# Projections and the first heads of attention: another order of DMAs, another place for the first score chunks, and one wait of ScalarE moved

**Profile.** How to read it: one execution, slowest core, us unless ns; L and a number is a source line. 1 busy time by engine, 2 the same in 40 slices (tenths; PEclk the granted TensorE clock), 3 DMA queues, 4 the chain that set the end, 5 groups by cost and what they waited for, 6 DMA issues and landing times. The chain is left out here.

```text
span 3008.0 us, 66231 instructions
## 1 busy us (share of the span) xinstructions
PE 2902.7 (97%) x27008; PEld 1266.9 (42%) x27008; DVE 2647.6 (88%) x2644; ACT 2399.2 (80%) x4488; POOL 481.8 (16%) x494
## 2 busy tenths in 40 slices
PE   8877999999999999999999999999999999999997
PEld 5533333333334333433344343333334333335665
DVE  1167899999999999999999999999999999984776
ACT  2215899998999999999999999999999888895443
POOL 2101111111111111111111111111111111003443
PEclk9988999999999999999999999999999999999999
DMA  6473433333332333223333333333333233223441
GB/s 200 158 251 124 111 98 99 99 99 98 98 97 93 96 97 96 90 94 95 96 94 95 96 96 99 99 99 99 99 97 97 92 97 97 85 65 125 135 124 57
DMA packets 203572, 318.48 MB, mean 106 GB/s; under 512 B 24400, under 2 KB 135632, under 8 KB 194800
## 3 DMA queue, kind: packets, MB, share of 16 engines
q1 hardware_dynamic: 203280, 314.40, 33.5%
HBM read 203.69 MB, written 110.10 MB: 104 GB/s over the span
## 5 line engine op out<-in xcount | busy, mean ns | idle before, releaser
L639 DVE TENSOR_REDUCE b_chunk_max<-pair 128x1 f32<-128x1024 f32 x2048 | 2416.0, 1220 | 84.2 <-PE pair L493 74.3
L604 ACT ACTIVATE b_probs<-pair 128x512 f32<-128x512 f32 x4096 | 2191.3, 596 | 269.1 <-PE pair L520 265.7
L520 PE MATMUL pair<-b_q,b_k 54*128 54x512 f32 x4096 | 1347.9, 553 | 34.2 <-issue 18.6
L532 PE MATMUL pair<-b_probs,b_v 128*32 128x256 f32 x16384 | 1297.1, 391 | 0.0
L493 PE MATMUL pair<-b_k,b_q 54*128 54x512 bf16 x4096 | 799.3, 387 | 2.0 <-DVE b_chunk_max L639 1.1
L520 PEld LDWEIGHTS pair<-b_q,b_k 54*128 54x128 f32 x4096 | 627.8, 190 | 136.9 <-ACT b_probs L604 71.6
L532 PEld LDWEIGHTS pair<-b_probs,b_v 128*32 128x32 f32 x16384 | 329.2, 108 | 556.0 <-issue 523.3
L493 PEld LDWEIGHTS pair<-b_k,b_q 54*128 54x128 bf16 x4096 | 196.6, 93 | 824.0 <-issue 783.9
L687 POOL TENSOR_TENSOR b_neg_parts<-b_neg_max,b_zeros 128x16 fp32r<-128x16 f32 x64 | 14.3, 223 | 2202.6 <-DVE b_neg_max L633 2202.6
L245 DVE TENSOR_TENSOR a_v<-pair,a_bv_rows 128x256 f32<-128x256 f32 x64 | 23.9, 419 | 138.6 <-PE pair L203 81.6
L1059 ACT ACTIVATE b_probs<-pair,c_b_col 128x512 f32<-128x512 f32 x128 | 77.5, 687 | 61.4 <-PE pair L1020 60.2
(11 more groups left out here) (54 smaller groups left out, 918.2 us busy)
## 6 DMA issues: line engine op xcount, KB each, us to landing
fine_parts<-b_fine SPq DMA_DIRECT2D x64, 512.0 KB, 14.1
b_k<-fine_parts SPq DMA_DIRECT2D x128, 256.0 KB
rows<-a_full SPq DMA_DIRECT2D x16, 1024.0 KB
v_rows<-a_v SPq DMA_DIRECT2D x4, 4096.0 KB, 15.3
b_row<-rows SPq DMA_DIRECT2D x64, 256.0 KB, 14.1
coarse_parts<-b_coarse SPq DMA_DIRECT2D x64, 256.0 KB, 10.7
b_q<-coarse_parts SPq DMA_DIRECT2D x128, 128.0 KB
b_k<-coarse_parts SPq DMA_DIRECT2D x128, 128.0 KB
```

Source lines behind the costliest of these rows:

```text
L520: nc.tensor.matmul(scores2[slot % XB], exact(k2[par][a:a + R2, t * P:(t + 1) * P]), exact(q2[par][a:a + R2, j // 2 * N:(j // 2 + 1) * N]), ...
L532: last = nc.tensor.matmul(out_ps[32 * j:32 * j + VW, half * VH:(half + 1) * VH], v2[head % 2][:, t * VW:(t + 1) * VW], probs[:, t % PR, j ...
L604: nc.scalar.activation(probs[:, t % PR, j * N:(j + 1) * N], scores2[slot_of(head, b) % XB], ACT.Exp).then_inc(slot_read, 1)
L639: nc.vector.tensor_reduce(chunk_max[head % 2][:, c:c + 1], scores1[c % 2][:, :], AX.X, ALU.max).then_inc(chunk_read, 1)
```

**Starting point.**

| what | value |
|---|---|
| time, median of 3 runs | 3009.18 us (3008.57 to 3009.19) |
| profiled execution | 3009.84 us, span 3008.0 us |
| busy in the span: PE, DVE, ACT, POOL | 97%, 88%, 80%, 16% |
| PE busy, granted clock, DMA share, 0 to 75 us | 65.95 us, 0.95, 0.61 |
| the same, 75 to 150 us | 66.71 us, 0.97, 0.47 |
| the same, 150 to 225 us | 59.08 us, 0.87, 0.72 |
| the same, 225 to 300 us | 59.22 us, 0.86, 0.40 |
| the same, 300 to 375 us | 70.27 us, 0.98, 0.41 |
| the same, 375 to 450 us | 74.52 us, 1.00, 0.32 |
| DVE busy, ACT busy, 375 to 450 us | 73.22 us, 67.63 us |

**Task.**

```python
Q = (x @ Wq + bq).reshape(B, S, H, Hd)          # K and V likewise
scores = jnp.einsum('bqhd,bkhd->bhqk', Q, K) * scale
scores = scores + _alibi_bias(S, H, x.dtype)[None]
attn = jax.nn.softmax(scores, axis=-1)
out = jnp.einsum('bhqk,bkhd->bqhd', attn, V).reshape(B, S, D)
return out @ Wo + bo
...
P = jnp.einsum('bsd,dr->bsr', x, U1)
H = jax.nn.gelu(jnp.einsum('bsr,rf->bsf', P, V1) + b1)
Q = jnp.einsum('bsf,fr->bsr', H, U2)
return jnp.einsum('bsr,rd->bsd', Q, V2) + b2
...
x = _layernorm(x + attention(x))
x = _layernorm(x + ffn(x))
```

**Patch.** Three things are done. SyncE's program for the projections is put into another order, with `store_values` of batch 0 behind the first loads for head 0, `store_rows` of batch 1 behind the first-pass loads of heads 0 and 1, the first maximum (`load_max(0)`) and the first-pass load of head 2 ahead of the stores of batch 3, and the second-pass load of head 1 ahead of the stores of batch 2. The same 40 chunks of the first pass are made in pairs at other places: behind every second Q and K tile of batches 2 and 3 and behind four V groups of batch 2, instead of behind all Q and K tiles and four V groups of batch 3; the turn of the first maximum comes behind V group 1 of batch 3 instead of group 4. ScalarE's wait for free probs, before at the start of every step, stands ahead of the last exponential of every second step, for the two steps that follow.

```diff
--- before.py
+++ after.py
@@ -254,6 +254,7 @@
 
 
 SKEW = 4
+PAIRS_IN_VALUES = {2: (0, 2, 4, 6), 3: ()}
 R1 = 3 * HD + 6
 R2 = 3 * HD + 6
 RM = R2 - 2
@@ -350,6 +351,15 @@
 
         return 2 * PR + (head * NT + t) * 2 + half + 1
 
+    def early_pair(b, tile, group):
+
+        places = [(2, i, None) for i in range(1, QK, 2)] + [(2, None, i) for i in PAIRS_IN_VALUES[2]]
+        places += [(3, i, None) for i in range(1, QK, 2)] + [(3, None, i) for i in PAIRS_IN_VALUES[3]]
+        if (b, tile, group) not in places:
+            return []
+        n = 2 * places.index((b, tile, group))
+        return [divmod(n, CH), divmod(n + 1, CH)]
+
     def run(first_phase, next_phase):
 
 
@@ -442,28 +452,33 @@
                     sp.dma_start(ramps[:, n, :, :], alibi["qk"[n] + "_fine"]).then_inc(ramps_in, 16)
                 first_phase["load_next_x"](sp, 1)
                 first_phase["store_rows"](sp, 0)
-                first_phase["store_values"](sp, 0)
-                first_phase["load_next_x"](sp, 2)
-                first_phase["store_rows"](sp, 1)
                 load_rows(0)
                 load_rows(1)
                 sp.wait_ge(ones_set, 8)
                 store_parts(0)
+                first_phase["store_values"](sp, 0)
+                load_pass1(0)
+                first_phase["load_next_x"](sp, 2)
                 load_rows(2)
-                load_pass1(0)
+                store_parts(1)
+                load_pass1(1)
+                first_phase["store_rows"](sp, 1)
                 sp.wait_ge(ramps_in, 32)
                 load_pass2(0)
-                store_parts(1)
+                store_parts(2)
                 load_rows(3)
-                load_pass1(1)
-                store_parts(2)
                 first_phase["store_values"](sp, 1)
                 first_phase["load_next_x"](sp, 3)
-                for b in range(2, B):
-                    first_phase["store_rows"](sp, b)
-                    first_phase["store_values"](sp, b)
+                load_pass2(1)
+                first_phase["store_rows"](sp, 2)
+                first_phase["store_values"](sp, 2)
                 load_max(0)
-                during(0)
+                load_pass1(2)
+                first_phase["store_rows"](sp, 3)
+                first_phase["store_values"](sp, 3)
+                load_rows(4)
+                store_parts(3)
+                load_max(1)
                 first_phase["stored_of"](sp, B - 1)
                 next_phase["load_constants"](sp)
                 for head in range(1, BH - 2):
@@ -553,20 +568,21 @@
                         block_of(head, t, 2 * half)
                         block_of(head, t, 2 * half + 1)
 
+                def chunk_pair(b, tile=None, group=None):
+
+                    for head, c in early_pair(b, tile, group):
+                        pass1_chunk(head, c)
+
                 pe.sem_inc(half_added, 2 * PR)
                 for b in range(B):
                     first_phase["transpose_x"](pe, b)
                     for i in range(QK):
                         first_phase["project_tile"](pe, b, i)
-                        if b == B - 1:
-                            pass1_chunk(0, 2 * i)
-                            pass1_chunk(0, 2 * i + 1)
+                        chunk_pair(b, tile=i)
                     for i in range(VG):
                         first_phase["project_values"](pe, b, i)
-                        if b == B - 1 and i < FIRST // 2:
-                            pass1_chunk(1, 2 * i)
-                            pass1_chunk(1, 2 * i + 1)
-                        if b == B - 1 and i == FIRST // 2:
+                        chunk_pair(b, group=i)
+                        if b == B - 1 and i == 1:
                             pe.wait_ge(ident_in, 16)
                             turn_max(0)
                 first_phase["free_banks"](pe)
@@ -596,6 +612,10 @@
 
                     act.wait_ge(max_turned, head + 1)
                     nc.scalar.copy(neg_rows[head % 2][:, :], turned_max(head)).then_inc(slot_read, 1)
+
+                def probs_free(tile):
+
+                    act.wait_ge(half_added, (tile + 1) * 2)
 
                 def exp_block(head, t, j):
 
@@ -612,14 +632,14 @@
                 copy_max(0)
                 for head in range(BH):
                     for t in range(NT):
-
-                        act.wait_ge(half_added, (head * NT + t + 1) * 2)
                         for half in range(2):
                             if t == LAG - 1 and half == 0 and head > 0:
                                 copy_out(head - 1)
                             if t * NB + 2 * half == TURN_AT and head < BH - 1:
                                 copy_max(head + 1)
                             exp_block(head, t, 2 * half)
+                            if half == 1 and t % 2 == 1:
+                                probs_free(head * NT + t + 2)
                             exp_block(head, t, 2 * half + 1)
                 next_phase["copy_turned"](act)
                 copy_out(BH - 1)
@@ -641,17 +661,19 @@
                     if c == 0 and head > 0:
                         negate(head - 1)
 
+                def chunk_pair(b, tile=None, group=None):
+
+                    for head, c in early_pair(b, tile, group):
+                        chunk(head, c)
+
                 dve.sem_inc(chunk_read, 2)
                 for b in range(B):
                     first_phase["copy_xT"](dve, nc.vector.tensor_copy, b, 0)
-                    if b == B - 1:
-                        for c in range(CH):
-                            chunk(0, c)
+                    for i in range(QK):
+                        chunk_pair(b, tile=i)
                     for i in range(VG):
                         first_phase["add_value_bias"](dve, b, i)
-                        if b == B - 1 and i < FIRST // 2:
-                            chunk(1, 2 * i)
-                            chunk(1, 2 * i + 1)
+                        chunk_pair(b, group=i)
                 for c in range(FIRST, CH):
                     chunk(1, c)
                 for head in range(2, BH):
```

**Predicted.** The prediction took TensorE to bound the kernel, busy 74.52 of 75 us in the heads. It summed 18 + 8 + 11 + 2 + 4 = 43 us to 2966 us, 8 times in 10 between 2948 and 2984 us.

**After the run.** Change in run time: -2.9%.

The kernel after takes 2921.33 us (median; 2921.06 to 2922.84), the kernel before, on the same chip, 3008.88 us: a ratio of 0.9711, 95% interval 0.9695 to 0.9728, or 87.5 us less. The profiled execution has a span of 2919.2 us.

A forecast was written before the change was run, and what follows sets the result against it.

The forecast's parts named there:

- ScalarE's wait should nearly always be met already: In the heads: moving ScalarE's wait for free probs gains little, counted as 4 us.
- visibly loses to exponentials: TensorE's visible loss in the heads, 11.8 us in 49 heads, 15 us for 64, of which 4 us were counted.
- The start, predicted at 39 us: First 260 us, before the heads: two shorter waits and less low clock, 18 + 8 + 11 + 2 us.
- the two waits: TensorE's gaps in batch 2's V groups, 23.67 us, and ahead of head 0, 14.10 us: 18 and 11 us saved.
- the clock term: Lower clock behind the gap in batch 2's V groups goes, about 8 us over the 64 us of batch 3.
- the places of the chunks: Same 40 chunks spread over batches 2 and 3: mainly keeps VectorE from pacing TensorE, no separate gain in the sum.
- The wait for V's store: Batch 2's V groups: TensorE's 23.67 us wait for the store of batch 1 shrinks by 18 us.
- the 6 us that I kept: Waiting left in batch 2's V groups, as the store stays behind first-pass loads and a later store of batch 1's rows.
- The wait ahead of head 0: 14.10 us gap ending on the maximum's load: earlier load and earlier turn of the maximum save about 11 us.
- The 2 us of low clock behind it: Behind the gap ahead of head 0: about 2 us of low clock go with the gap.
- The 8 us of lower clock in batch 3: Four matmuls at 1.98 us against 1.74 us earlier, over the 64 us of batch 3: about 8 us saved.

**Why the prediction was wrong.**

**The main cause: ScalarE's wait was priced at 4 us and is worth about 60 us.** Of the 87.5 us that the whole change saves, moving this wait alone saves two thirds: the kernel before with only the wait moved took 2947.5 us beside 3006.99 us, ratio 0.9801 (0.9784 to 0.9817), and the kernel after with only the wait put back took 2981.02 us. The forecast was 2966 us, with a low end of 2948 us; the measured time is 2921.33 us, which the kernel could not have reached without this term.

**The step that failed: "ScalarE's wait should nearly always be met already", and what TensorE "visibly loses to exponentials" as its price.** A step of a head makes four blocks of scores, numbered 0 to 3, in three banks of PSUM in turn, and ScalarE takes the exponential of each block. The wait for free probs, the buffer that takes a step's exponentials, was indeed met, but it pushed another wait out of place. An exponential with two waits carried the one that was met long ago, and the wait for its scores, which is met last, stood in an event instruction ahead of it, an instruction of 17 ns of its own that does nothing but wait. Before, exponential 0 of a step started 0.671 us after its block of scores; after, 0.612 us. That delay lies on a loop: exponential 0 frees the bank that block 3 needs, block 3 holds up TensorE's products with V and its chunk of first-pass scores, and behind these comes the next step's block 0. So it is paid in each of the 1,024 steps: a head took 38.6 us before and 37.7 us after, 0.058 us less per step. It is not the number of waits: with the wait at the new place but in every step, as many as before, the kernel took 2921.41 us. Nor is it the place as such: with the wait left at the start of the step and only written behind the wait for the scores, the kernel of before took 2948.2 us.

**Why the profile seemed to deny it.** The bound on that term was TensorE's idle time put down to exponentials, 11.8 us in 49 heads, and TensorE was taken to set the pace because it was busy 74.52 of 75 us. But it shows 74.55 of 75 us in the kernel after too, at a rate 2.4% higher, and the same small idle time, 10.9 us against 11.3 us. The ends of matmuls are modelled, and a held-up block of scores shows as a longer group, not as a gap: in the timeline of PE of the kernel before, blocks 2 and 3, of which the second waits for ScalarE, read 0.70 us together, blocks 0 and 1 read 0.58 us, and neither pair has a gap. What could be seen was ScalarE's regular 0.22 us of waiting per step, 178.1 us in 738 times in the same answer as the 11.8 us that was used. The prediction did not count it, as it took TensorE alone for the bound; yet here the two engines waited for each other once per step, in a loop, and 0.059 us less ahead of exponential 0 made the step 0.057 us shorter. The Trainium skill, in "Perfetto Trace Analysis" under "Identifying the Most-Contended Engine", calls the busy share of matmuls a bad measure of how close TensorE is to its limit, because they are pipelined; the trace agrees that it does not tell here, with 993.96 and 994.11 us of 1000 at two rates that differ by 2.4%.

**The start, predicted at 39 us, gave about 26 to 29 us; the two waits were the right ones, the size of the first and the clock term were not, and the places of the chunks were missed.** DMA order and chunk places without the moved wait took 2981.02 us, 26 us less than before, and head 0's first scores start 29.3 us earlier in the trace of the whole change.

- The wait for V's store was to shrink from 23.67 us by 18 us. It is 10.55 us now, so 13 us went: the store is issued at 137.95 us instead of 148.04 us, still behind loads for heads 0 and 1 and the rows' stores. The direction and the reason held, the 6 us that I kept were too few. With the new DMA order but the chunks back in batch 3 the wait is 14.28 us, so the order took off some 9 us, and the chunks that TensorE makes ahead of it the rest.
- The wait ahead of head 0, 14.10 us, was to shrink by 11 us and is gone: the load of the first maximum is issued at 212.49 us, in 2.65 us instead of 7.80 us, and head 0's first scores follow directly on a chunk. The 2 us of low clock behind it went by half at most: before, head 0 began at 252.99 us with 8.7 us at a granted clock of 0.50; after, it still has 6.8 us at 0.50, from 226.65 us on.
- The 8 us of lower clock in batch 3 were not there to be won as computed. A group of four matmuls, 1.98 us, was compared with an eighth of a run of 32, 13.90/8 = 1.74 us. But the granted clock between 175 and 225 us is 1.00 before as well as after, and the kernel after shows 8 matmuls in 3.70 us there, 1.85 us for four. In the single records the matmuls of the long run start 0.429 us apart, and so do those of the short group, but for 0.534 us behind its first; the rest of the difference is the modelled tail of the last matmul, 0.592 us, which a short group spreads over fewer.
- The places of the chunks were counted as nothing but relief for VectorE. They are the larger part of the start's gain: with the chunks, and the turn of the first maximum that follows them, put back to batch 3 the kernel took 2938.2 us, 17 us more. The chunks of batch 2 are work that TensorE does while stores land (88.32 us busy between 100 and 200 us, against 81.20 us with the chunks back); and without them there batch 3 waits 4.38 us for the store of rows, instead of 0.57 us, and head 1 another 4.85 us.
- A gap ahead of head 2 has grown from 4.47 to 7.10 us, right behind the issue of that head's maximum at 300.42 us. It takes a little back, and no run tried to remove it.

**What to carry to other kernels.**

Where an instruction on a loop has two waits, see which of them sits in the event instruction ahead of it. Here it had to be the one that is met early, with the instruction itself carrying the one that is met last: writing the late wait first and the early one behind it took 59 us off, and moving the early wait to an exponential that runs well behind its block anyway did the same. When a pair of engines shows a short wait of one for the other at every step, add up the delays around the ring of buffers before calling either of them the bound, and do not take TensorE's busy share, or its idle time, as the limit of what the ring can give.

**What was not expected of the hardware.**

An event instruction of 17 ns ahead of an exponential delayed its start behind its scores by 0.06 us (0.671 against 0.612 us) when it held the wait that was met last, and by nothing that the time shows when it held the early one: 389 of them in 1000 us at 38.6 us per head, 424 at 37.7 us. Nor did the late wait cost anything in an event ahead of a step's last exponential, 425 of them at 37.7 us, where ScalarE is still at work on the one before. The Trainium skill, in "Perfetto Trace Analysis" under "Identifying Dependency Chains", notes that instructions which wait for several engines may have such event instructions put in front of them. The trace shows this for two waits on one engine too: both waits of these exponentials are for TensorE, on two semaphores, and there is an event in front of each exponential that has both and none in front of the others. Which of the two waits lands there is told by the runs alone: of the orders tried, the wait written directly ahead of the instruction went into the event instruction, and the one written first into the exponential itself.
